# Two middle stages of a fused LoRA and quantised-weight kernel merged into one, with x turned by DMA transposes from natural f16 parts

### Which function is being tuned?

```python
def lora(x, A, B, ids):            # A (64, 2048, 16), B (64, 16, 2048)
    return einsum('bnr,bor->bno', einsum('bni,bri->bnr', x, B[ids]), A[ids])

def linear(x, weight, bias, scale, wq, wscale, zp, bq, bscale):
    W = weight + einsum('i,ijk->jk', scale * wscale, wq) + dot(scale, zp)   # wq (8, 2048, 2048) int32
    b = bias + einsum('i,ij->j', scale * bscale, bq) + dot(scale, zp)
    return einsum('bsi,oi->bso', x, W) + b

x = x + lora(x, L0_A, L0_B, itok_B_4_50)
x = x + linear(x, L1_weight, L1_bias, ...)
```

### What does the change do?

Stages two and three become one list of 48 slots (24 blocks, two tiles each), written out without hardware loops. A V row of the second half now belongs to six slots (three blocks), and the stacked products come behind the last block; their split into parts (`half_g`) stands between the first `t_build` steps of stage four. For blocks 9 to 31 nothing of x goes through TensorE or PSUM: ScalarE writes the scaled high f16 part of the whole block in natural layout, VectorE the low part in one operation, and SyncE issues two DMA transposes of 512 KB into `xt`, and behind them, on the same queue, the load of the next x block (which ScalarE issued before). Its sums for the scale come one slot earlier. Blocks 0 to 8 are turned as before.

```diff
+        def early(j):
+            return j - 1 in BY_DMA and j >= 2
+        def x_steps(j):
...
+            late = 2 * (j - 1)
...
+            if early(j):
+                return [(late - 1, 11.5, "x_abs"), (late, 0.5, "x_pow2"), (late, 1, "x_high"), (late, 5, "x_low")]
...
+            for slot, steps in enumerate(main_steps):     # SyncE
+                for _, kind, i in steps:
+                    if kind == "terms":
+                        r, n = i
+                        ahead = r * PIECES + n + WQ_SLOTS
+                        if ahead < 2 * ROWS * PIECES:
+                            load_wq(ahead // PIECES, (ahead % PIECES,))
...
+                    elif kind == "x_low":
+                        sp.wait_ge(x_lo_ok, sum(n <= i for n in BY_DMA))
+                        sp.wait_ge(tile_done, MAIN_N0 + 2 * (i - 2) + 3)
+                        sp.wait_ge(kept[i % 2], 32 * (1 + i // 2))
+                        for part, own in enumerate((x_high, x_low[:])):
+                            sp.dma_start_transpose(out=xt[:, i % 2, part], in_=own).then_inc(xt_in[i % 2], 16)
+                        if i + 1 < MAIN:
+                            sp.dma_start(x_nat[:], x_v[FIRST + i + 1]).then_inc(x_in, 16)
...
+            def x_to_high(j):                             # ScalarE
...
+                act.wait_ge(x_scale, FIRST + j + 1)
+                if turned:
+                    x_landed(act, turned[-1])
+                act.activation(tiles_first(x_high), x_nat[:].rearrange("p (c k) -> p k c", k=KB), ACT.Copy,
+                               scale=x_sc[:, j % PER_BATCH, 0:1]).then_inc(x_scaled, 1)
...
+            def x_to_low(j):                              # VectorE
+                dve.wait_ge(x_scaled, FIRST + j + 1)
+                dve.scalar_tensor_tensor(tiles_first(x_low[:]), x_nat[:].rearrange("p (c k) -> p k c", k=KB),
+                                         x_sc[:, j % PER_BATCH, 0:1], tiles_first(x_high), ALU.mult,
+                                         ALU.subtract).then_inc(x_lo_ok, 1)
...
+            def main():                                   # TensorE
+                for slot, steps in enumerate(main_steps):
...
+                    if c == 0:
...
+                        x_landed(pe, j)
+                        t_product(q, x_t)
+                    pe.wait_ge(acc_free, MAIN_N0 + slot + 1)
+                    for k in range(KB):
...
+                        product_step(acc[slot % ACC_BANKS], j % 2, c, k)
...
+            main()
             pe.wait_ge(a_back, 16)
-            for c in range(HALF // TILE):
-                g_product(a_again, vt1[:, :, :, c * TILE:(c + 1) * TILE], TILE, STEPS + c, 2 * ROWS, p3.g0)
-            for it in range(p3.batches):
-                batch(p3, it, it == p3.batches - 1)
-            batch_again(p4, 0)
+            for c in range(COLS):
+                g_product(a_again, vt1[:, :, :, c * TILE:(c + 1) * TILE], TILE, STEPS + c, 2 * ROWS, MAIN_GROUPS)
+            batch_again()
```

More of the change, by code:

```diff
@@ L134, in build_program @@
         diag = sb("diag", [P, P], F32)
+        x_low = sb("x_low", [P, D], F16)
         t_lo = sb("t_lo", [P, RANK], F32)
@@ L258, in build_program @@
         assert count == SETUP_GROUPS
[L260 to L304, removed]
@@ L306, in build_program @@
-        FB = FIRST // PER_BATCH
[L307 to L310, removed]
+        FB = FIRST // PER_BATCH
+        MAIN = BLOCKS - FIRST
+        COLS = HALF // TILE
+        SLOTS = MAIN * COLS
+        MAIN_N0 = STEPS * FIRST
+        BY_DMA = tuple(range(1, MAIN))
+        ROW_SLOTS = SLOTS // ROWS
@@ new lines, in build_program @@
+        main_steps = [[] for _ in range(SLOTS)]
+        for j in range(MAIN):
+            for slot, at, kind in x_steps(j):
+                main_steps[slot].append((at, kind, j))
+            main_steps[2 * j].append((0.2, "t_parts", j))
+            main_steps[2 * j].append((8.5, "tt", j))
+            if j + 1 < MAIN and j + 1 not in BY_DMA:
+                for m, at in enumerate(X_TURN_AT):
+                    main_steps[2 * j + 1].append((at, "x_turn", (j + 1, m)))
+        for i in range(ROWS):
+            for slot, at, n in ROW_TERMS:
+                main_steps[row_slot(i, slot)].append((at if slot >= 0 or i else n, "terms", (ROWS + i, n)))
+            at_scale, at_turn = main_steps[row_slot(i, ROW_SCALE)], main_steps[row_slot(i, ROW_TURN)]
+            at_scale += [(V_ABS_AT, "v_abs", ROWS + i), (V_POW2_AT, "v_pow2", ROWS + i), (V_SCALED_AT, "v_scaled", ROWS + i)]
+            at_turn += [(at, "v_turn", (ROWS + i, m)) for m, at in enumerate(V_TURN_AT)]
+            at_turn += [(SPREAD_AT, "v_spread", ROWS + i), (ROWS_AT, "v_rows", ROWS + i)]
@@ new lines, in build_program, with x_landed @@
+        main_steps = [sorted(steps, key=lambda s: s[0]) for steps in main_steps]
+        main_group, count = {}, SETUP_GROUPS
+        for steps in main_steps:
+            for _, kind, i in steps:
+                if kind in ("x_turn", "v_turn"):
+                    main_group[kind, i] = count
+                    count += 1
+        MAIN_GROUPS = count
+        def x_landed(eng, j):
+            if j in BY_DMA:
+                eng.wait_ge(xt_in[j % 2], 32 * sum(n % 2 == j % 2 for n in BY_DMA if n <= j))
+            elif j == 0:
+                eng.wait_ge(tr_free, TR_BANKS + SETUP_GROUPS)
+            else:
+                eng.wait_ge(tr_free, TR_BANKS + main_group["x_turn", (j, GROUPS - 1)] + 1)
@@ L312, in build_program @@
+        P4_N0, P4_TILES = MAIN_N0 + SLOTS, PER_BATCH * COLS
+        P4_CHUNKS = (2, 3)
         T_POOL, V_POOL = 4, 4
@@ L399, in _ @@
                 load_wq(r, range(AHEAD, PIECES))
[L400 to L405, removed]
+            load_wq(ROWS, range(WQ_SLOTS))
+            load_weight(ROWS, v_nat[:], first_group["v_turn", ROWS - 2] + GROUPS)
+            for slot, steps in enumerate(main_steps):
+                for _, kind, i in steps:
+                    if kind == "terms":
[3 more added lines that the diff above has]
+                            load_wq(ahead // PIECES, (ahead % PIECES,))
+                    elif kind == "v_turn" and i[1] == GROUPS - 1 and i[0] + 1 < 2 * ROWS:
+                        load_weight(i[0] + 1, v_nat[:], main_group[kind, i] + 1)
+                    elif kind == "x_low":
[6 more added lines that the diff above has]
+                            sp.dma_start(x_nat[:], x_v[FIRST + i + 1]).then_inc(x_in, 16)
             sp.wait_ge(wq_used, 2 * ROWS * PIECES)
@@ L410, in _ @@
                 store_g(sp, STEPS + c, slice(HALF + c * TILE, HALF + (c + 1) * TILE),
-                        half_parts(c), g_out)
-            sp.wait_ge(g_out, 16 * G_STORES * (HALF // TILE))
+                        half_parts(c), g_out[c])
+            for c in range(HALF // TILE):
+                sp.wait_ge(g_out[c], 16 * G_STORES)
             for slot in range(2):
@@ L549, in _ @@
                     store_tile(out_v[q, :, cols], i, i % 2, cols)
[L551 to L570, removed]
-                        cols = slice(c * TILE, (c + 1) * TILE)
[L572 to L577, removed]
@@ L579, in _ @@
-            stacks_ready(p2)
-            with pool.Fori(0, p2.batches) as it:
-                batch(p2, it, True)
-            for it in range(p3.batches):
-                batch(p3, it, it < p3.batches - 1)
-            pool.wait_ge(g_out, 16 * G_STORES * (HALF // TILE))
-            pool.wait_ge(gb_out, 16 * OUTS // P)
+            pool.wait_ge(g_first_out, 16 * G_STORES * STEPS)
+            pool.wait_ge(gb_out, 16 * ROWS)
+            for j in range(MAIN):
+                b = FB + j // PER_BATCH
+                if j % PER_BATCH == 0:
+                    pool.wait_ge(tile_done, MAIN_N0 + 2 * j + 1)
+                    for c in range(COLS):
+                        cols = slice(c * TILE, (c + 1) * TILE)
+                        pool.dma_start(g_st[0:6 * RANK, cols], g_dram[b, :, cols]).then_inc(gs_in[c], 16)
+                        pool.dma_start(g_st[6 * RANK:STACK, cols], gb_dram[:, cols]).then_inc(gs_in[c], 16)
+                for c in range(COLS):
+                    store_tile(out_v[FIRST + j, :, c * TILE:(c + 1) * TILE], MAIN_N0 + 2 * j + c, c, slice(c * TILE, (c + 1) * TILE))
+                    if j % PER_BATCH == PER_BATCH - 1 and c == 0 and b + 1 < BATCHES:
+                        pool.wait_ge(t_done, FIRST + j + 1)
+                        load_bt(b + 1)
@@ L798, in _ @@
             act.wait_ge(a_out, 16)
[L800 to L817, removed]
-                            act.wait_ge(kept[j % 2], 32 * (k0 + it * 2 + j // 2))
-                            tt_copy(q, j % 2)
-                            act.wait_ge(tt_ok, q + 1)
-                            keep(bass.ds(q, 1), xt[:, j % 2], j % 2, kept[j % 2])
-                        r = ROWS + it * 2 + j // 2
-                        if ph.rows and j % 2 == 1 and ci == 0:
-                            v_abs_sums(r, v_nat[:])
```

(197 more changed lines are left out.)

79 lines of the change are left out of this document (34 added, 45 removed).

### What does the profiler show before the change?

How to read it: one execution, slowest core, us unless ns; L and a number is a source line. 1 busy time by engine, 2 the same in 40 slices (tenths; PEclk the granted TensorE clock), 3 DMA queues, 4 the chain that set the end, 5 groups by cost and what they waited for, 6 DMA issues and landing times.

```text
span 1655.1 us, 23985 instructions
## 1 busy us (share of the span) xinstructions
PE 1495.4 (90%) x8946; PEld 842.9 (51%) x8946; DVE 977.8 (59%) x1578; ACT 530.7 (32%) x832; POOL 375.6 (23%) x539
## 2 busy tenths in 40 slices
PE   0436888999999999999999999999999999999996
PEld 0335777787555555555445554444444444444442
DVE  2797676813667665765522121999666566666650
ACT  1464432223443453434413331223222222222220
POOL 2034453442111120121101111222212121222211
PEclk9978999999999999999999999999999999999998
DMA  8887788874797777886522322232222222222210
GB/s 251 283 322 263 277 292 308 301 271 165 266 324 276 277 273 271 314 284 242 211 99 104 130 103 101 85 118 79 94 90 83 89 84 78 83 96 99 96 64 26
DMA packets 91415, 300.84 MB, mean 182 GB/s; under 512 B 19658, under 2 KB 23196, under 8 KB 80193
## 3 DMA queue, kind: packets, MB, share of 16 engines
q1 hardware_dynamic: 60272, 188.00, 33.4%
q10 hardware_dynamic: 14768, 70.13, 11.4%
q0 software_dynamic: 16288, 41.55, 7.1%
HBM read 226.05 MB, written 73.18 MB: 181 GB/s over the span
## 4 chain that ended last, share of the span: by engine, by line
PE 61%; DMA 16%; DVE 8%; issue 6%; ACT 3%; DVEq 2%; POOL 1%; ACTq 1%; POOLq 0%; SPq 0%
PE acc L1366 18%; PE tr L1439 18%; PE acc L1439 13%; DMA wq_sb<-in_wq 13%; PE acc L1350 4%; DVE v_nat L952 3%; PE tr L1265 3%; PE g_ps L1283 2%; DVEq L921 2%; ACT xf L646 2%; DMA half<-in_lora_a 1%; DVE half L952 1%; PE tr L1445 1%; PE misc L1293 1%; DMA x_nat<-in_x 1%
## 5 line engine op out<-in xcount | busy, mean ns | idle before, releaser
L1366 PE MATMUL acc<-vt,xt 128*128 128x512 f16 x2304 | 525.9, 380 | 0.0
L1366 PEld LDWEIGHTS acc<-vt,xt 128*128 128x128 f16 x2304 | 223.8, 98 | 235.9 <-issue 2.3
L952 DVE SCALAR_TENSOR_TENSOR v_nat<-wq_sb,coef,v_nat 128x1024 f32<-128x1024 int32 x192 | 243.1, 1293 | 63.6 <-DMA wq_sb<-in_wq 61.6
L492 POOL TENSOR_TENSOR out_sb<-out_sb,v_inv 128x512 f32<-128x512 f32 (+1 forms) x88 | 94.3, 1072 | 658.5 <-ACT out_sb L711 658.4
L610 POOL TENSOR_TENSOR xt<-xt,v_inv 128x512 f32<-128x512 f32 x56 | 70.7, 1263 | 395.7 <-ACT xt L872 395.1
L1439 PE MATMUL tr<-vt,wq_sb 128*128 128x512 f16 x672 | 149.6, 379 | 0.8 <-issue 0.8
L1439 PE MATMUL acc<-half,wq_sb 128*128 128x512 f16 x672 | 149.6, 379 | 0.0
L932 DVE TENSOR_TENSOR xt<-tr,xt 128x512 f16<-128x512 f32 x104 | 68.6, 686 | 119.0 <-ACT xt L653 119.0
L1350 PE MATMUL acc<-vt,half 128*128 128x256 f16 x1152 | 130.9, 275 | 1.4 <-ACT out_sb L711 1.4
L1350 PEld LDWEIGHTS acc<-vt,half 128*128 128x128 f16 x1152 | 112.8, 99 | 16.4 <-ACT out_sb L711 2.2
L711 ACT ACTIVATE out_sb<-acc,x_sc 128x512 f32<-128x512 f32 (+1 forms) x80 | 47.8, 599 | 221.0 <-PE acc L1371 132.9
(11 more groups left out here) (193 smaller groups left out, 1847.4 us busy)
## 6 DMA issues: line engine op xcount, KB each, us to landing
wq_sb<-in_wq SPq DMA_DIRECT2D x256, 512.0 KB, 6.3
x_nat<-in_x ACTq DMA_DIRECT2D x29, 1024.0 KB, 7.4
xt_parts<-xt ACTq DMA_DIRECT2D x26, 1024.0 KB
wq_sb<-xt_parts SPq DMA_DIRECT2D x42, 512.0 KB, 4.2
out<-out_sb POOLq DMA_DIRECT2D x56, 256.0 KB, 2.8
out<-xt POOLq DMA_DIRECT2D x56, 256.0 KB, 2.9
v_nat<-in_weight SPq DMA_DIRECT2D x12, 1024.0 KB, 4.9
v_nat<-xt_parts SPq DMA_DIRECT2D x14, 512.0 KB, 4.2
```

What stands on the lines that cost most here:

```text
L492: pool.tensor_tensor(own, own, v_inv[:, cols], ALU.mult).then_inc(out_ready, 1)
L952: dve.scalar_tensor_tensor(dst, wq_sb[:, n % WQ_SLOTS, :], coef[:, 0, a:a + 1], dst, ALU.mult, ALU.add).then_inc(wq_used, 1)
L1366: pe.matmul(bank[:], xt[:, slot, px, k, :], vt[half][:, pv, k, col:col + TILE], start=(k == 0 and s == 0), stop=False)
```

### How fast was the old version?

| what | value |
|---|---|
| time, median of 3 | 1648.95 us |
| profiled execution: its time, its span | 1656.68 us, 1655.1 us |
| PE busy over the span | 1495.4 us, 90% |
| DVE, ACT, POOL busy | 977.8, 530.7, 375.6 us |
| 430 to 770 us (stage two): PE, DVE, ACT busy of 340 us | 325.70, 219.86, 152.05 us |
| same: DMA share, rate | 0.79, 278 GB/s |
| 830 to 1010 us (end of the stacked products, stage three): PE, DVE, ACT busy of 180 us | 179.00, 41.59, 53.83 us |
| same: DMA share, rate | 0.29, 107 GB/s |
| granted TensorE clock in both stretches | 0.99, 1.00 |

### What was expected?

TensorE was taken to bound stages two and three: 640 us before, 574 us after with the stacked products, 66 us less. With about 1 us a block given back, 45 us less: 1603 us, range 1575 to 1690 us.

### Did it help?

New time over old: 1.030, so slower.

The changed kernel takes 1699.74 us (median of 4, 1692.53 to 1705.9) against 1648.99 us before: a ratio of 1.030, 95% interval 1.0266 to 1.0335. It is 51 us slower; the forecast was 46 us faster.

The account below looks back on a forecast made before the run.

Parts of the forecast that it names:

- TensorE's work per block: Merged stages two and three: 20.8 us matmuls, 1.4 us small products, 0.8 us V row; 23.0 us a block, 552 us for 24.
- about 1 us a block: Merged stage: part of the 66 us gain lost to x landing late or ScalarE's evacuations held up, leaving 45 us less.
- The slow side of the forecast: Merged stage: loop of x takes 28 us a block, TensorE waits 5 us in each, about 1705 us; slower by over 1%: 0.23.
- sums, scale, high and low: Operations on x between its landing and its two transposes in the merged stage, put at about 8 us.
- waits for VectorE between transposed groups: TensorE's waits, like 1.88 us before V's first group, mostly go in the merged stage, with wq spread over a third more time.

### Why was the prediction wrong?

**The main cause.** The DMA route of x made the kernel slower because its transposes ran in the stage in which the second half of V is still loaded, through the same queue of SyncE and the same DMA engines: a pair of transposes of one block held that queue for 6.2 us where plain copies of the same bytes held it for 1.1 us, and V's loads behind it were issued late. (The merged stage is taken from the first rank product of block 8 to the first stacked product; the rank parts are the split rank-16 products that TensorE turns in the middle of each block's first tile; wq is the quantised weight, which VectorE adds up into V.) With x turned on TensorE again and everything else of the change kept, the kernel took 1649.15 us instead of 1699.74, and the merged stage 593 us instead of 642. With the transposes replaced by plain copies of the same bytes on the same queue, the stage took 596 us and the kernel 1654.35 us. With the transposes kept but V's loads left out, the stage took 566 us and TensorE's wait for the rank parts was gone. So what made the kernel slower is the transposes beside V's loads, not the merging and not the loop of x by itself. The rest of the route, with plain copies, used up what it freed TensorE of: 596 us against 593 us with x on TensorE.

**TensorE's work per block was right.** The forecast was 23.0 us a block, or 552 us for 24. In the kernel after, TensorE stood idle for 61 of the 642 us (54.8 us for the rank parts, 5.1 us for x, 1.1 us for V), and a granted clock of 0.94 took at most 0.06 x 642 = 38 us, some of it within those waits; that leaves at least 543 us, 22.6 us a block. Without V's loads the clock was 1.00 and TensorE was busy 549.9 of 566.2 us, 22.9 us a block.

**The step that failed: "about 1 us a block" given back, from x landing late or ScalarE's evacuations held up behind it.** The stage took 642 instead of 552 us: 90 us, 3.8 us a block, while TensorE seldom waited for x (5.1 us) and not for evacuations. The step priced the new transfers only by when x lands; it put at nothing what they do to the other loads of the queue. With plain copies for the transposes 47 of the 90 us were gone, and with the transposes kept but V's loads left out 76. A pair of transposes kept SyncE's queue 6.2 us (617.39 to 623.6 us), and the next x, V's weight row and the wq pieces stood behind it and behind the queue's wait for the low part (185 us over the stage). VectorE, in order, waited 87.6 us for weight rows and 68.2 us for wq, with the split of the rank parts behind those terms; TensorE waited for the split 15 times, 54.8 us. Most of these waits also cost the clock: after 13 of the 15 the next 24 matmuls took 6.96 to 8.27 us (7.03 us after a wait of 3.96 us), against 5.34 us without a wait.

**The slow side of the forecast came near by luck.** It gave each transpose the 6.5 us to landing of a wq piece of the same size, a loop of x (load, sums, scale, high and low part, transposes) of 28 us a block and 1705 us in all. Measured were 5.4 and 6.0 us to landing, 27.3 us from one pair of transposes to the next, and 1699.74 us. That number was near, but its mechanism was not: it had TensorE waiting for the loop of x, and without V's loads that loop kept up with 23.6 us a block. In the kernel after, the loop is long because VectorE, late with V's terms, holds up the scale of x (ScalarE waited 95 us for it over the stage, and 19 us without V's loads). Its operations were undersized too: sums, scale, high and low were put at about 8 us, and in the block shown they took about 2.4, 1.1, 3.8 and 3.7 us, 11 us together.

The Trainium skill, page "Advanced Engine Details and Errata", section "X-Bar Transpose (TRN2)", says that transposing DMAs on trn2 are as fast as regular ones. The runs here do not agree: by the engines' busy shares (0.82, 0.75 and 0.66 of the stage with transposes, copies and neither), a 512 KB transpose within on-chip memory took an estimated 3.0 us of all 16 engines and a plain copy of the same bytes 1.2 us.

**Not foreseen: 20 us at the start of stage four.** The diff moved the stacked products to the end of the stage. SyncE's loads for stage four stand behind the stores of their parts, which had been hidden behind stage three before; now TensorE waited 16.9 us and then ran its first tile at the lower clock (13.17 us instead of 10.52). With these loads put first, the kernel took 1679.54 us, 20 us less. This stood in the diff and belonged in the sum.

**The merging was right, and worth about 20 us.** That waits for VectorE between transposed groups would go with V's work spread over a third more time was borne out: merged, with x on TensorE, the 24 blocks took 593 us, against 614 us in two stages, and TensorE's waits in them fell from 18 to 4 us. The wait before stage four, 16.3 us there, took most of it back, so that the kernel came out even.

The sum from before to after, in the profiled executions: 7.2 us earlier into the stage, 28.8 us more in it (20.5 us gained by the merging, 49.3 us lost by the DMA route), 16.9 us of wait, 2.7 us more behind it: 41.2 us, against 41.4 us between the spans (1655.1 and 1696.5 us). The medians differ by 51 us, as the profiled execution before was 8 us above its median; the 7.2 us, which lie ahead of the stage, may be part of that, which is not shown.

Open: how much of the 49 us is the hold of SyncE's queue and how much the load on the DMA engines. The run with V's loads on ScalarE's queue (1886.04 us) speaks against the queue alone: the low part's transpose landed after 21.5 us instead of 6.0, and held SyncE for 11.0 us instead of 4.4 (medians); but ScalarE's own waits blur its time. Putting the transposes alone on another queue, or V's loads ahead of them on the same one, was not tried. Open too is how much of the 30 us between the stage with plain copies (596 us) and that without V's loads (566 us) is traffic and how much the queue's wait for the low part.

### What carries over to other kernels?

Work moved from a full TensorE to the DMA engines must be priced against the traffic of the same stage, and in the order of the queue that carries it: look who stands behind the new transfers, and which engine has later work in program order behind those loads. When a step is moved to the end of a stage, read again what each queue has behind it; a store that was hidden in the middle can hold up the next stage's first load. A transfer's price should be measured alone and beside its neighbours before it is put in a sum; here the same transposes went with a stage of 566 us without the other loads and one of 642 us with them.

### What did the runs show of the hardware?

- A DMA transpose of 512 KB goes in small packets: the 46 of them added 95,677 packets (187,111 against 91,434 with x on TensorE), 2,080 each, or about 252 bytes a packet. As plain copies the same bytes added 6,621 packets (98,055 in all), 144 each.
- Transposes share the engines badly with large transfers from another queue: when V's loads ran on ScalarE's queue, the low part's landing rose from 6.0 to 21.5 us, the high part's from 5.4 to 8.6 and a wq piece's from 6.4 to 14.2 us. The Trainium skill, page "DMA: Bandwidth & Descriptors", section "Rules for kernel authors", says that the rings of two issuing engines are interleaved packet by packet. The trace does not show the order of the packets; the landing times agree in so far as both sides slowed.
- One operation of ScalarE and one of VectorE over 128x2048 that write f16 in tile order from f32 read with a stride took 3.8 and 3.7 us, while ScalarE's scaling of the same elements in place and in order took 2.0 us. Which of stride, type and order costs was not tried.
- Of TensorE's 15 waits for the rank parts, 13 (2.3 to 5.6 us) were followed by stretches at the lower of its two levels (1.2 instead of 2.4 GHz; matmuls of up to 634 ns instead of 379); one of 0.4 and one of 2.6 us were not. The mean granted clock of the stage was 0.94 against 1.00 with x on TensorE.
